# Rows of q and k ordered channel first: one transfer per slot, strided keys, and an earlier stack, variance and flips

### What is the reference?

```python
# x: (16, 96, 32, 32)
# 1. a selective-scan block, on three views of the image (as is, flipped in w, flipped in h)
def branch(xi):
    h = conv3x3(xi)                       # 96 -> 32 channels
    xn = layer_norm(tokens(h))            # 1024 tokens x 32
    return mamba(xn) + skip_scale * xn    # 64 inner channels x 16 states, scanned over 1024 tokens
y = concat([branch(x), branch(x[..., ::-1]), branch(x[:, :, ::-1, :])])
x = x + (layer_norm(y) @ proj_w.T + proj_b)          # of group_norm(x)

# 2. neighborhood attention on the group norm of that: three branches, two heads of 16 channels each
qkv = xp @ qkv_w.T + qkv_b                            # 96 -> 3 x (3 x 32)
for (K, d) in ((3, 1), (5, 2), (7, 3)):               # window K x K, dilation d
    q, k, v = this branch's third, split in 2 heads of 16
    attn = softmax(q * 16 ** -0.5 . k[window] + rpb)
    y = attn . v[window]
x = x + (concat(y) @ proj_w.T + proj_b)
```

### What was edited?

The weights of q and k are turned so that the rows come in the order channel of the head, branch, head. All 96 rows of a part then go into a slot in one transfer (12 per image). For k, every branch is computed from the ungrouped input by one matmul per half; the scores of branches 1 and 2 read their keys at a stride of 2 or 3. For q, whose columns must stay grouped, three 96-row matmuls with zero-filled weights accumulate over the branches. The turned weights are made by GpSimd at tile 35, and no longer in the start-up, and the bias of q and k is turned by a small matmul instead of by three loads. k now goes before q. In the scan phase the parts and the stack of unit 0 are taken up earlier, the second half of image 1's convolution, its variance, its normalization and its flips come earlier, the xn4 transfers of units 3 to 5 are at tiles 8, 12 and 18 (before 11, 11 and 18), the in_x of unit 2 is one tile earlier, and the residual adds are later.

```diff
-QK_LOADS = 2 * SLOTS * NBR
+QK_LOADS = 2 * SLOTS
@@ positions
+    if what == "k" and br:
+        v = x.rearrange("p (h w) -> p h w", h=H)
+        if br == 1:
+            c, t = divmod(i, 2)
+            first = c // 2 + 2 * 6 * t
+            return v[:, first:first + 2 * KROWS1 - 1:2, c % 2::2]
+        a, b = CLASS2[i][:2]
+        return v[:, a::3, b::3]
@@ schedule
-    at(0, ("bc", 0, 3), ("mid", 0, 0), ("mid", 0, 1), ("sp_exp", 1), ("sp_log", 1), ("lo", 0, 1), ("stack", 0), lag=0)
+    at(0, ("stack", 0), ("bc", 0, 3), ("sp_exp", 1), ("sp_log", 1), lag=0)
...
+            x_at = first + 5 - (n == 2)
-            at(first + 5, ("in_x", n))
+            at(x_at, ("in_x", n))
...
-            at(max(first - 6, 11), ("xn4", n), lag=0)
+            at((8, 12, 18)[n - 3], ("xn4", n), lag=0)
...
-    at(1, ("var", 1, 0))
-    at(3, ("xhat", 1, 0), lag=0)
+    at(2, ("var", 1, 0))
+    at(4, ("xhat", 1, 0), lag=0)
     for n in range(3):
-        at(1 + n, conv(1, 1, 2 * n, 2 * n + 2))
-    at(4, conv(1, 1, 6, 9))
+        at(1 + n, conv(1, 1, 3 * n, 3 * n + 3))
-    at(8, ("var", 1, 1))
-    at(10, ("xhat", 1, 1), lag=0)
+    at(5, ("var", 1, 1))
+    at(7, ("xhat", 1, 1), lag=0)
-    at(8, ("residual", 0), lag=0)
-    at(12, ("residual", 1), lag=0)
+    at(16, ("residual", 0), lag=0)
+    at(18, ("residual", 1), lag=0)
     for br in range(NBR):
-        at(11 + br, ("flip", 1, br, None), lag=0)
+        at(8 + br, ("flip", 1, br, None), lag=0)
+    at(35, ("turn_qk",), lag=0)
...
-    at(slot(5, 5), ("qk", 0, 0, 0))
-    at(slot(5, 6), ("qk", 0, 0, 1))
-    at(slot(5, 7), ("ahi", 0, 0), lag=0)
-    at(slot(5, 7), ("qk", 0, 1, 0))
+    for n in range(4):
+        at(slot(5, 4 + n), ("qk", 0, 1 - n // 2, n % 2))
+    at(slot(5, 6), ("ahi", 0, 1), lag=0)
+    at(slot(5, 7), ("qk_load", 0, 1, 0), lag=0)
...
+        if T == DIRECT:
+            put(("scan", *divmod(T - 1, TILES)))
         put(("tile", U, t))
         if T == 0:
-            put(("rest", 0, 1), ("scan", 0, 0))
-        elif T > 1:
+            put(("rest", 0, 1), ("mid", 0, 0), ("mid", 0, 1), ("lo", 0, 1), ("scan", 0, 0))
+        elif T > 1 and T != DIRECT:
             put(("scan", *divmod(T - 1, TILES)))
...
-    put(("sum", last, TAPS - 2), ("qk", 0, 1, 1), ("sum", last, TAPS - 1), ("gate", last), ("qk_load", 0, 0, 0),
-        ("ahi", 0, 1), ("arest", 0, 0), ("arest", 0, 1), ("amid", 0, 0), ("qk_load", 0, 1, 0), ("amid", 0, 1),
-        ("out", 1, 0), ("out", 1, 1), ("alo", 0, 0), ("alo", 0, 1), ("zero", 1), *(("qk_load", 0, f, m) for m in (1, 2) for f in range(2)))
+    put(("sum", last, TAPS - 2), ("sum", last, TAPS - 1),
+        ("ahi", 0, 0), ("arest", 0, 1), ("arest", 0, 0), ("amid", 0, 1), ("qk_load", 0, 0, 0), ("amid", 0, 0), ("gate", last),
+        ("out", 1, 0), ("out", 1, 1), ("alo", 0, 1), ("alo", 0, 0), ("zero", 1), *(("qk_load", 0, f, m) for m in (1, 2) for f in (1, 0)))
@@ SyncE, qk_load
-                        for br in range(NBR):
-                            sp.dma_start(qk_st[I][slot * HD:(slot + 1) * HD, f, br * HEADS:(br + 1) * HEADS, :],
-                                         parts[rows_of(br), f, m, :]).then_inc(qk_loaded, 16)
+                        sp.dma_start(qk_st[I][slot * HD:(slot + 1) * HD, f, :, :], parts[:, f, m, :]).then_inc(qk_loaded, 16)
@@ TensorE, qk
-                    for br in range(NBR):
-                        i = nc.tensor.matmul(front[rows_of(br), :], qk_w[:, f, rows_of(br)], xg[:, br, columns(h)], start=True, stop=True)
+                    if f:
+                        i = nc.tensor.matmul(front[0:C, :], k_turned, xg[:, 0, columns(h)], start=True, stop=True)
+                    else:
+                        for br in range(NBR):
+                            i = nc.tensor.matmul(front[0:C, :], q_turned[br], xg[:, br, columns(h)], start=br == 0, stop=br == NBR - 1)
@@ GpSimd
+                elif name == "turn_qk":
+                    read_of(pool, ("in_z", UNITS - 1))
+                    for b in range(NBR):
+                        m = nc.gpsimd.memset(q_turned[b], 0.0)
+                    m.then_inc(turn_done, 1)
+                    pool.wait_ge(turn_done, 1)
+                    for b in range(NBR):
+                        nc.gpsimd.tensor_copy(turned(k_turned)[:, :, b, :], qk_w[:, 1, b, :, :])
+                        m = nc.gpsimd.tensor_copy(turned(q_turned[b])[:, :, b, :], qk_w[:, 0, b, :, :])
+                    m.then_inc(turn_done, 1)
```

More of the change, by code:

```diff
@@ L195, in schedule @@
         if n > 1:
+            x_at = first + 5 - (n == 2)
             at(first + 3 + 3 * (n == 3), ("in_z", n))
-            at(first + 6, ("silu_table",), *(("silu_z", U) for U in ((0,), (1, 2), (3, 4), (5,))[n - 2]), lag=0)
-            at(first + 5, ("in_x", n))
-            at(first + 6, ("ln_table",), lag=0)
+            at(x_at + 1, ("silu_table",), *(("silu_z", U) for U in ((0, 1), (2,), (3, 4), (5,))[n - 2]), lag=0)
+            at(x_at, ("in_x", n))
+            at(x_at + 1, ("ln_table",), lag=0)
             at(base - 1, ("dt", n), ("sp_exp", n), ("sp_log", n))
@@ L298, in schedule @@
     for n in range(4):
-        at(pair(0, 6 + 2 * n), ("qk", 1, *divmod(n, 2)))
-    for f, first in enumerate((9, 13)):
+        at(pair(0, 6 + 2 * n), ("qk", 1, 1 - n // 2, n % 2))
+    for f, first in ((1, 9), (0, 13)):
         for n, name in enumerate(("ahi", "arest", "amid", "alo")):
             at(pair(0, first + n), (name, 1, f), lag=0)
-    for n, f, m in ((12, 0, 0), (13, 0, 1), (15, 1, 0), (15, 0, 2), (17, 1, 1), (17, 1, 2)):
+    for n, f, m in ((11, 1, 0), (13, 1, 1), (14, 1, 2), (15, 0, 0), (17, 0, 1), (17, 0, 2)):
         at(pair(0, n), ("qk_load", 1, f, m), lag=0)
@@ L437, in program @@
         out_w = w["out"].rearrange("p (h c) -> p h c", h=2)
-        qk_w = w["qk"].rearrange("p (f c) -> p f c", f=2)
+        qk_w = w["qk"].rearrange("p (f b h d) -> p f b d h", f=2, b=NBR, h=HEADS)
+        q_last = sb("q_turned", [C, C])
         v_w = w["v"].rearrange("p (b c) -> p b c", b=NBR)
@@ L472, in program @@
         qk = early[:, NBR * L:(NBR + 2) * L].rearrange("p (f l) -> p f l", f=2)
+        k_turned = early[:, (NBR + 2) * L:(NBR + 2) * L + C]
+        at_in = WEIGHT_AT["in_x"][1].start
+        q_turned = [wts[0:C, at_in + n * C:at_in + (n + 1) * C] for n in range(2)] + [q_last[:, :]]
         xn4 = sb("xn4", [128, 2, L])
@@ L538, in program @@
         select_done = sem("select_done")
+        turn_done = sem("turn_done")
         conv_b_done = sem("conv_b_done")
@@ L639, in program @@
         select = raw_tile(128, DIRECT, 128)
-        qk_turned = raw_tile(C, 2, C)
-        qkv_b = raw_tile(C, 2)
+        turn = raw_tile(C, C)
         bc_w0 = raw_tile(128, 2 * 128).rearrange("p (n o s) -> p n o s", n=2, o=D8)
@@ L654, in need, with turned @@
                 eng.wait_ge(s, value)
+        def turned(x):
+            return x.rearrange("p (d b h) -> p d b h", b=NBR, h=HEADS)
+        ident_by = ident[0:C, 0:C].rearrange("p (b h d) -> p b d h", b=NBR, h=HEADS)
         def sm(I, n, k=1):
@@ L790, in _ @@
                     sp.dma_start(dst[rows_of(U)], io["weights"][WEIGHT_AT[name]].rearrange("(c t) o -> c t o", t=TAPS)).then_inc(rest_loaded, 16)
-            for b in range(NBR):
-                sp.dma_start(qkv_b[rows_of(b)], io["weights"][WEIGHT_AT["qkv_b"]][rows_of(b), 0:2].rearrange("(h d) f -> d h f", h=HEADS)).then_inc(rest_loaded, 16)
             for U in range(2):
@@ L837, in _ @@
                         read_of(sp, ("in_z", U - 2))
+                        read_of(sp, ("in_x", U - 2))
                     src = xseq[rows_of(br), I, 0:L]
@@ L923, in _ @@
                 elif name == "join_weights":
-                    pe.wait_ge(rest_loaded, 16 * 11)
+                    pe.wait_ge(rest_loaded, 16 * 8)
                     for h in range(2):
@@ L929, in _ @@
                     nc.tensor.matmul(y_ps[0:C, 129:130], w["o"], w["qkv_b"][:, 2:3], start=True, stop=True)
+                    pe.wait_ge(select_done, 2)
+                    nc.tensor.matmul(y_ps[0:C, 130:132], turn, w["qkv_b"][:, 0:2], start=True, stop=True)
                     pe.wait_ge(proj_scaled, 1)
@@ L1102, in _ @@
                     I, f, h = item[1:]
-                    pe.wait_ge(xg_done, 2 * (I + 1))
-                    pe.wait_ge(select_done, 3)
-                    pe.wait_ge(xg_done2, len(CLASS2) * (I + 1))
-                    for br in range(NBR):
-                        i = nc.tensor.matmul(front[rows_of(br), :], qk_w[:, f, rows_of(br)], xg[:, br, columns(h)], start=True, stop=True)
+                    pe.wait_ge(turn_done, 2)
+                    pe.wait_ge(xg_done, 2 * I + 1 + (f == 0))
+                    if f == 0:
+                        pe.wait_ge(xg_done2, len(CLASS2) * (I + 1))
+                    if f:
[3 more added lines that the diff above has]
+                            i = nc.tensor.matmul(front[0:C, :], q_turned[br], xg[:, br, columns(h)], start=br == 0, stop=br == NBR - 1)
```

(16 more changed lines are left out.)

### What does the profiler show before the change?

The page is one execution under the profiler, slowest core; times in us unless marked ns, Lnnn a source line. Parts: engine busy times, 40 slices in busy tenths (PEclk is TensorE's granted clock), DMA queues, the critical chain, the costliest instruction groups (busy, mean ns, idle before and its releaser), DMA issues.

```text
span 390.5 us, 4852 instructions; the slowest of 8 cores (382.3 to 390.5 us)
## 1 busy us (share of the span) xinstructions
PE 288.5 (74%) x1508; PEld 115.0 (29%) x1508; DVE 280.4 (72%) x525; ACT 212.5 (54%) x450; POOL 195.5 (50%) x177
## 2 busy tenths in 40 slices
PE   1899998697654685767884875589864698957884
PEld 1433232231100110110110121112344367845662
DVE  4324168477999259999999998998632457837884
ACT  1114565337856455485565463265532868847691
POOL 2200014274669236885775676685711746524460
PEclk9999999779985577896799899557995589968999
DMA  7569650662008403430250062000341004310101
GB/s 193 127 60 84 78 99 0 159 145 81 0 16 161 132 2 51 112 94 0 68 136 0 14 132 57 0 1 0 90 106 48 2 13 100 96 39 3 42 3 40
DMA packets 17163, 25.22 MB, mean 65 GB/s; under 512 B 3918, under 2 KB 11296, under 8 KB 17138
## 3 DMA queue, kind: packets, MB, share of 16 engines
q1 hardware_dynamic: 16994, 24.52, 29.5%
q10 hardware_dynamic: 144, 0.39, 0.4%
HBM read 11.92 MB, written 3.57 MB: 40 GB/s over the span
## 4 chain that ended last, share of the span: by engine, by line
PE 31%; DVE 22%; issue 14%; SPq 12%; DMA 10%; ACT 6%; POOL 2%; ACTq 0%; DVEq 0%; POOLq 0%
SPq L887 11%; DVE hs L1558 9%; PE psum L955 8%; DVE hs L1551 5%; DMA xn<-xseq 3%; PE psum L1052 2%; DMA stack<-part 2%; PE psum L1173 2%; PE psum L1150 2%; PE psum L978 2%; PE psum L1069 2%; PE psum L1032 2%; ACT arena L1186 2%; DVE stack L1602 2%; PE psum L998 1%
## 5 line engine op out<-in xcount | busy, mean ns | idle before, releaser
L1702 POOL TENSOR_TENSOR hs<-hs,arena 128x1024 f32<-128x1024 f32 x47 | 111.4, 2370 | 73.2 <-DVE hs L1558 30.3
L1558 DVE TENSOR_TENSOR_SCAN hs<-psum,hs 128x1024 f32<-128x1024 f32 x48 | 109.2, 2278 | 0.0
L1186 ACT ACTIVATE psum<-psum,a_col 128x1024 f32<-128x1024 f32 x48 | 52.0, 1084 | 77.0 <-PE psum L1052 72.5
L1551 DVE TENSOR_TENSOR hs<-psum,arena 128x1024 f32<-128x1024 f32 x48 | 58.2, 1212 | 28.1 <-PE psum L1032 21.9
L1729 POOL TENSOR_TENSOR stack<-stack,rden 128x384 f32<-128x384 f32 (+4 forms) x50 | 34.9, 699 | 47.7 <-DVE rden L1609 47.7
L1052 PE MATMUL psum<-stack,pick_dt 96*128 96x512 bf16 x90 | 33.4, 460 | 25.3 <-DVE hs L1558 25.3
L1186 ACT ACTIVATE stack<-stack,mx 128x192 f32<-128x192 f32 (+4 forms) x100 | 41.3, 417 | 19.0 <-DVE mx L1602 19.0
L1032 PE MATMUL psum<-stack,pick_dt 96*128 96x512 bf16 x90 | 34.3, 470 | 15.7 <-DVE hs L1551 10.8
L955 PE MATMUL psum<-early 96*96 96x512 f32 x72 | 38.5, 676 | 1.9 <-DVE early L1473 1.9
L1602 DVE CUSTOM_DVE_ANT_0 stack<-psum,bias 128x192 f32<-128x192 f32 (+4 forms) x100 | 27.1, 308 | 16.8 <-PE psum L1132 16.2
L1069 PE MATMUL psum<-hs,consts 128*32 128x512 f32 x192 | 34.0, 770 | 2.1 <-ACT early L1186 1.0
(11 more groups left out here) (174 smaller groups left out, 472.1 us busy)
## 6 DMA issues: line engine op xcount, KB each, us to landing
arena<-bc_scratch SPq DMA_DIRECT2D x10, 512.0 KB
stack<-part SPq DMA_DIRECT2D x24, 192.0 KB, 3.3
qk_st<-parts SPq DMA_DIRECT2D x36, 64.0 KB, 2.2
hs<-parts SPq DMA_DIRECT2D x36, 64.0 KB, 2.2
xn<-xseq SPq DMA_DIRECT2D x4, 512.0 KB, 7.3
xin<-in_x SPq DMA_DIRECT2D x2, 384.0 KB, 6.9
out<-xin SPq DMA_DIRECT2D x4, 192.0 KB, 2.1
plane_scratch<-plane_scratch SPq DMA_DIRECT2D x2, 332.8 KB
```

Source lines behind the costliest of these rows:

```text
L1186: return nc.scalar.activation(out, in_, func, **k)
L1551: tt(hs[:, T % RING, :], dx_ps, bc[:, v, 0, :], ALU.mult).then_inc(u_done, 1)
L1558: nc.vector.tensor_tensor_scan(state, dt_ps[T % 2], state, 0.0, ALU.mult, ALU.add).then_inc(scan_done, 1)
L1702: tt(state, state, bc[:, v, 1, :], ALU.mult).then_inc(hc_done, 1)
```

### How fast was the old version?

| | before |
|---|---|
| measured time, median of 3 | 391.79 us (391.55 to 392.58) |
| profiled execution: its time, and the span of its slowest core | 392.33 us, 390.5 us |
| busy TensorE / VectorE / ScalarE / GpSimd | 288.5 / 280.4 / 212.5 / 195.5 us |
| convolutions and start of the scans | 0 to about 92 us |
| scan tiles | to about 259 us |
| first score matmul of image 0 | 298.09 us |
| chain that ended last | PE 31%, DVE 22%, issue 14%, SP queue 12%, DMA 10%, ACT 6% |

### Faster or slower?

Run time went down by 4.2%.

The changed kernel takes 375.61 us (374.52 to 377.15) beside 392.19 us (391.55 to 393.7) for the kernel before in the same runs: ratio 0.9575, interval 0.953 to 0.962, 16.6 us less. The profiled execution took 374.52 us, its slowest core 372.7 us. Ratios here compare only executions in the usual fast state, and where a kernel also had executions in the slower state (one die at a lower clock) its median and range leave them out.

The account below looks back on a forecast made before the run. It took the kernel to be bound by different things in turn, with three stalls where the change acts. 391.8 - 8 - 1.5 - 8.2 - 4.5 + 8 = 377.6 us, 376 with some matmuls hidden under scans; range 368 to 384.

Parts of the forecast that it names:

- the sign: Whole kernel: faster by over 0.3% with chance 0.94, within 0.3% 0.03, slower 0.03.
- the two waits for q and k: Attention: TensorE's stalls for the last q and k rows, 8.2 us in image 0 and 4.5 in image 1, both go.
- the price of q: Attention: three full matmuls per half replace three narrow ones, 4 us more per image, mostly where TensorE is busy.
- the sum: Whole kernel: 391.8 - 8 - 1.5 - 8.2 - 4.5 + 8 = 377.6 us, then 376 as some matmuls hide under VectorE's scans.
- the wait of the scans behind unit 3's transfer: Scan phase: xn transfer moved ahead of the B and C broadcasts returns 8 us of VectorE's 11.1 us loss.
- an earlier stack of unit 0 in the start-up: Start-up: unit 0's bf16 parts no longer stand behind the first GpSimd product of 2.35 us, saving 1.5 us.
- The loads should end before TensorE's other work: Attention: keys first and a third of the issues let loads finish early, removing stalls of 8.2 and 4.5 us.
- Strided keys: Attention scores: reading keys at a stride costs little, as matmuls of 192 columns are a small part of a pair.
- the gain of image 0: Attention, image 0: TensorE's 8.2 us wait for the last q and k rows goes.

### Why was the prediction right, and where its steps were off?

**The time and the sign.** 376 us with a range of 368 to 384 was forecast and 375.61 us measured. The main cause has two parts. The larger one (about 9 to 10 us) is the one forecast, a transfer taken out from behind others: the changed kernel issues the four shifted copies of unit 3 (xn4) ahead of the two 512 KB broadcasts of B and C and not behind them. With the old slots of the xn4 transfers alone put back the kernel took 385.1 us, 8.8 us more by the ratios; with xn4 at its old tile but ahead of the broadcasts it took 374.7 us. The smaller one is the new order of the q and k rows: with all scan-phase moves undone and only those rows turned, the kernel took 386.7 us, 0.9844 of the time before, 6.1 us less. Of the forecast's terms, those of the scan phase and of the two waits for q and k came as described; the price of q did not, and two effects, of about 6 and 3 us, stood in no term. That the sum still met the time is in part luck.

**The scan phase, 8 us and 1.5 us more: both terms near.** The forecast gave 8 us to the wait of the scans behind unit 3's transfer and 1.5 us to an earlier stack of unit 0 in the start-up. The last scan starts 9.5 us earlier (268.7 to 259.2 us, medians of the cores). In the same medians the scan of tile 13, the last ahead of that wait, starts at 122.6 us and not at 125.3, and from there to the scan of tile 15 it is 8.8 us and not 16.7: 7.9 us for the wait. The 2.7 us ahead of it are less sure. With all scan-phase moves undone tile 13 starts at 123.9 us, which leaves 1.3 us for them, and on the slowest core it starts at 124.68 us beside 125.27 before; the stack was not moved by itself in any run. Such a lead counts only with the transfer out of the way: with only the xn4 slots put back, and the early stack, variance and flips kept, tile 13 starts at 123.1 us and yet the last scan at 269.0.

Most of the lead of the start-up is lost on its way. On the slowest core the scan of tile 5 starts at 88.11 us and not at 93.50; that of tile 6 at 96.23 and not 96.81. In between stands a new wait, in the timeline of the changed kernel:

```profile
86.55 1.28 ACT L1232 ACT_TABLE_LOAD   x1
...
89.62 2.02 PE L990 MATMUL psum<-sq,consts 96*96 96x512 f32 x2 [2.79 <-ACT xz L1214]
...
95.09 1.22 DVE L1579 TENSOR_TENSOR hs<-psum,arena 128x1024 f32<-128x1024 f32 x1 [4.70 <-PE psum L1056]
```

TensorE's list has the variance of image 1 next, and it waits 2.79 us for an activation of ScalarE that stands behind a table load and the silu of z; VectorE waits 4.70 us after it. Four of the eight cores have this wait of 4.70 us, the others one of 0.8 to 2.0.

**The wait for the rows of q and k, 8.2 us and 4.5 us: gone.** The sum had both in full. (An issue of the kernel before took 0.59 us in the median, not the 0.63 of the forecast, which changes nothing in it.) Six of the eight cores have no such wait left in image 0, two have 2.0 us, and none has one in image 1. That the keys' place ahead of q and the earlier start do not do this alone is shown by the changed kernel with each slot loaded by three transfers again: 387.5 us, with 7.4 to 7.9 us of waiting in image 1 and 2.9 to 9.3 in image 0 (5 us per image of that are owed to its dearer, uneven transfers, as an estimate). "The loads should end before TensorE's other work" holds on six cores, and only because that work became slower. Before, the 36 transfers took 25.3 us from the first issue (272.75 us) to the first score; on core 0 now, the 12 take 25.3 us as well (257.76 to 283.03 us). They start while the last scans still run, pause for the parts of q, and then move some 120 to 126 GB/s. Where a core does that work at full clock, in the changed kernel and in the ones with the scan phase or the xn4 slots put back, it waits 1.9 to 2.1 us.

**The price of q, 8 us less 1.6 us hidden: the number was near, the step was wrong.** With the queries of two branches left out, the kernel is 5.3 us faster, where the forecast had 6.4. But the forecast put the matmuls' own time on TensorE's path, 4 us for each image. Image 0's are done under VectorE's scans (the last end at 263.8 us, before VectorE's last product ends at 263.9) and cost nothing that can be seen; image 1's cost at most 1.7 us. The rest of the 5.3 us came from the granted clock, which without these matmuls stayed full over most of the work ahead of the first score: 13.8 us and not 19.7 for the same list. The length of the matmuls was read rightly: a trio of q now takes 2.81 us at full clock, where three narrow ones side by side took 0.99. The Trainium skill ("TensorE: Matmul & The Clock Gate", Part 3: Packing small matmuls) says that matmuls on different column groups of the array run at the same time; the trace agrees, with 0.99 us for a trio beside 1.93 us for two full matmuls of 96 rows and 512 columns. The turned row order spreads each branch's rows over all column groups and gives that up.

**Strided keys: nearly free, as forecast.** By form, before and then after, the score matmuls of image 1 (160 keys at a stride of 2, 128 queries) have a mean of 248 and 253 ns:

```profile
L1132 PE MATMUL psum<-hs 96*128 96x160 bf16 x16 | 2.6, 248 | 0.0
```

```profile
L1160 PE MATMUL psum<-hs 96*128 96x160 bf16 x16 | 2.7, 253 | 0.0
```

At a stride of 3 it is a little more (110 keys: 234 and 261 ns), on few matmuls.

**What no step foresaw.** The forecast took the gain of image 0 to appear at its first score. It does not: from the last scan to the first score the stage shrank by 0.7 us only. TensorE's wait for the transfers is gone there, but its half-clock stretch now lies over the work ahead of the first score (granted clock 0.50 from 276 to 296 us, where it was 0.50 from 294 to about 314): on the slowest core that work takes 19.7 us, beside 13.7 on a core that does it at full clock and 12.4 before, in each case without the wait for the transfers. That is 6.0 us for the clock and 1.3 more, nearly all of it a new wait for ScalarE. In return a wait that the forecast did not have went away: in the pairs of image 0 TensorE had stood 3.1 us, on every core, until GpSimd had regrouped image 1's input, and k no longer needs that input. These pairs take 41.5 us and not 47.7, 6.3 us less: about 4.2 for the transfers and 3.1 for GpSimd, less at most 1.7 for the q matmuls. That leaves 6.3 - 4.2 - 3.1 + 1.7 = 0.7 us for everything else there, an estimate by difference. The half clock ahead of the first score (6.0 us on six cores) took about what the forecast had charged to q (6.4 us), which is how a sum without either of these effects still met the time. Neither the clock nor the GpSimd wait was changed by itself in a run.

### What carries over to other kernels?

When a transfer on the path lands late, look at what its issuing queue did just before: a wait for a store and a megabyte of broadcasts stood ahead of it here, and with the two entries swapped the kernel took 374.7 us and not 385.1. Count issues as well as bytes, and when the transfers are merged, look for the next limit: here some 120 GB/s into slots of 16 rows. A start-up that runs ahead gains nothing if the next in-order wait takes the lead back, so follow each saving to the stage that sets the end. Leaving work out does not price it when the granted clock moves with it: compare the same list of work on cores with and without the half-clock stretch. And list every wait of a stage before giving what is left over to the clock.

### What did the runs show of the hardware that was not expected?

- **Merged transfers are limited by something other than issuing.** With one 64 KB transfer at a time the queues are busy 0.37 to 0.42 of the time at 92 to 105 GB/s. With 192 KB transfers the share is full, and yet only 20% more flows. In the changed kernel:

```profile
308.00:312.00 4.00, 4.00 (x22) 2.25 (x20) 2.78 (x10) 3.22 (x12) 1.42 (x2) 1.00 1.07 121
...
320.00:324.00 4.00, 4.00 (x56) 3.60 (x54) 3.03 (x17) 3.74 (x15) 1.74 (x3) 1.00 1.04 126
```

  A transfer of the merged kind lands 3.8 to 9.6 us after its issue, where the small ones took 2.2. The Trainium skill ("SBUF — State Buffer", Door 1: The DMA port swizzle) states that 16 adjacent partitions reach 4 of the 16 ports, about 109 GB/s; the measured 120 to 126 GB/s is a little above that, and several transfers to different slots are in flight here. The measurement decides; that the ports are the limit was not tried.
- **The price of an issue depends on its shape.** In these copies the queue took 0.59 us for 32 rows or 96 rows and 0.73 us for 30 or 36 (medians).
- **The half-clock stretch moves, and differs between cores.** On the slowest core it lasted from about 292 to 316 us before, having begun after some 2 us without work on TensorE, and from about 273 to 298 us after, where TensorE had been busy with gaps of 0.90 and 1.25 us. The same list of work took 19.7 us with the stretch over it and 13.7 us on cores 0 and 4 without it, in one execution of one program. Cores 0 and 4 of the changed kernel were granted 0.77 and 0.78 from 273 to 291 us, the other six 0.50 to 0.51; on core 0 the stretch lay between about 283 and 293 us alone. Why it falls where it does stays open.
